# A post-LN attention and fp4 feed-forward block on eight cores: the program rewritten with separable decay, ones inside V, bit-level quantisation and a fused feed-forward

**Trace summary.** How to read it: one execution, slowest core, us unless ns; L and a number is a source line. 1 busy time by engine, 2 the same in 40 slices (tenths; PEclk the granted TensorE clock), 3 DMA queues, 4 the chain that set the end, 5 groups by cost and what they waited for, 6 DMA issues and landing times.

```text
span 3298.8 us, 26073 instructions; the slowest of 8 cores (3253.6 to 3298.8 us)
## 1 busy us (share of the span) xinstructions
PE 1610.1 (49%) x7186; PEld 555.5 (17%) x7186; DVE 2228.2 (68%) x3256; ACT 979.5 (30%) x892; POOL 33.1 (1%) x53
## 2 busy tenths in 40 slices
PE   5887555455554555555550010000027667663298
PEld 2332111111111111111220000000013223221143
DVE  2002877778777777777358878888867888888323
ACT  1112444444444444444351111111112222222022
POOL 0000000000000000000000000000000000000000
PEclk9777556666667666666785555555558888887599
DMA  5110000000000000000251111111100111111344
GB/s 77 26 26 18 18 23 18 22 18 22 18 22 18 20 15 20 16 13 10 72 181 43 40 51 38 39 38 39 38 13 18 38 39 39 45 39 39 114 170 160
DMA packets 91551, 141.19 MB, mean 43 GB/s; under 512 B 59666, under 2 KB 59666, under 8 KB 91410
## 3 DMA queue, kind: packets, MB, share of 16 engines
q1 hardware_dynamic: 76290, 90.76, 8.9%
q0 software_dynamic: 10512, 31.99, 3.8%
q10 hardware_dynamic: 4608, 16.78, 1.3%
HBM read 104.35 MB, written 36.18 MB: 43 GB/s over the span
## 4 chain that ended last, share of the span: by engine, by line
DVE 49%; PE 21%; issue 14%; ACT 8%; DMA 6%; DVEq 1%; SPq 1%; ACTq 0%; POOL 0%; POOLq 0%
DVE SDr L524 13%; ACT PT L536 5%; PE ps_o L922 5%; PE ps_q L328 4%; DVE qc L188 4%; DVE qxn L158 4%; DVE qr L151 4%; PE ps_av L472 2%; PE ps_q L348 2%; DVE qc L178 2%; DVE qm L183 2%; DVE qc L185 2%; DVE qc L160 2%; PE ps_tp L216 2%; DVE qm L173 2%
## 5 line engine op out<-in xcount | busy, mean ns | idle before, releaser
L524 DVE TENSOR_TENSOR SDr<-ps_s,Wd 128x512 f32<-128x512 f32 x1024 | 641.2, 682 | 337.9 <-PE ps_s L498 253.2
L536 ACT ACTIVATE PT<-SDr 128x2048 bf16<-128x2048 f32 x256 | 474.9, 1902 | 474.4 <-DVE SDr L524 426.9
L498 PE MATMUL ps_s<-QT,KT 64*128 64x512 bf16 x1024 | 269.1, 514 | 378.2 <-DVE SDr L524 371.6
L472 PE MATMUL ps_av<-PT,VV 128*64 128x512 bf16 x1024 | 281.3, 541 | 244.5 <-DVE QT L562 244.5
L164 ACT ACTIVATE qcc<-qc 128x1024 bf16<-128x1024 bf16 (+1 forms) x84 | 99.0, 1179 | 882.5 <-DVE qc L160 882.5
L816 PE MATMUL ps_g<-wgT,x1qT 128*128 128x512 bf16 (+1 forms) x768 | 213.6, 432 | 181.0 <-DVE hbuf L835 180.3
L479 PE MATMUL ps_d<-PT,ones 128*64 128x512 bf16 x1024 | 276.4, 531 | 0.0
L216 PE MATMUL ps_tp<-idn,wqo 128*128 128x128 bf16 x352 | 51.4, 291 | 459.6 <-DVE wqo L189 430.8
L498 PEld LDWEIGHTS ps_s<-QT,KT 64*128 64x128 bf16 x1024 | 62.5, 98 | 724.8 <-issue 724.8
L822 PE MATMUL ps_u<-wuT,x1qT 128*128 128x512 bf16 (+1 forms) x768 | 184.4, 387 | 0.0
L922 PE MATMUL ps_o<-wdT,hin 128*128 128x512 bf16 x704 | 154.9, 384 | 2.0 <-DMA x1in<-x_scr 2.0
(11 more groups left out here) (110 smaller groups left out, 2121.2 us busy)
## 6 DMA issues: line engine op xcount, KB each, us to landing
awst<-wd SPq DMA_DIRECT2D x16, 704.0 KB
wst<-wu SPq DMA_DIRECT2D x11, 1024.0 KB
hqT_scr<-hqT POOLq DMA_DIRECT2D x16, 704.0 KB, 3.4
hin<-hqT_scr SPq DMA_DIRECT2D x16, 704.0 KB
xres<-x SPq DMA_DIRECT2D x16, 512.0 KB, 4.1
x_scr<-ra ACTq DMA_DIRECT2D x16, 512.0 KB, 2.8
x1sl<-x_scr SPq DMA_DIRECT2D x8, 1024.0 KB
x1in<-x_scr SPq DMA_DIRECT2D x16, 512.0 KB
```

Source lines behind the costliest of these rows:

```text
L472: p.do("tensor", lambda e, kt=kt, PT=PT, rq0=rq0, h=h: e.matmul(out=ps_av.ap()[rq0:rq0 + 64, :], lhsT=VVa[:, kt, h * 64:(h + 1) * 64], rhs ...
L498: e.matmul(out=ps.ap()[:, b2 * 512:b2 * 512 + QC], lhsT=KTa[rq0:rq0 + 64, hp, kt * 128:(kt + 1) * 128], rhs=QTa[rq0:rq0 + 64, hp, qc * QC: ...
L524: return e.tensor_tensor(out=SDr.ap()[:, s8 * 512:(s8 + 1) * 512], in0=ps.ap()[:, b2 * 512:b2 * 512 + QC], in1=wd_ap, op=ALU.mult)
L536: e.activation(out=PT.ap()[:, 4 * g * QC:(4 * g + 4) * QC], in_=SDr.ap()[:, r8 * 2048:(r8 + 1) * 2048], func=AF.Exp), sA, 1)
```

**Starting point.**

| what | value |
|---|---|
| time (median of 3 runs) | 3274.11 us |
| the profiled execution: span of the slowest core | 3298.8 us |
| spans of the 8 cores | 3253.6 to 3298.8 us |
| busy PE / DVE / ACT | 1610.1 / 2228.2 / 979.5 us |
| attention, roughly 220 to 1560 us | DVE 968 of 1340 us busy, PE 733, ACT 578 |
| 1700 to 2390 us (x1 and weights to fp4) | DVE 552 of 690 us busy, PE 70 |
| 2390 to 2960 us (gate and up) | DVE 462, PE 347 of 570 us |
| one fp4 chain of VectorE, 1024 wide | reduce 1220 ns, scale 195, reciprocal 553, multiply 1225, five of 694, two of 1228, multiply 1225 |

**Task.**

```python
q, k, v = (x @ W.T + b).reshape(B, T, 16, 64)   # for Wq, Wk, Wv
scores = einsum('bqhd,bkhd->bhqk', q, k) * 64 ** -0.5
scores = scores * exp(-alpha * abs(i_q - i_k))  # alpha = 0.01
out = einsum('bhqk,bkhd->bqhd', softmax(scores), v) @ Wo.T + bo
x = layernorm(x + out)

def fp4(x):                                     # blocks of 16 of the last axis
    scale = maximum(max(abs(xb)) / 6, 1e-12)
    return GRID[searchsorted(MID, abs(xb / scale))] * sign(xb) * scale
# GRID 0 .5 1 1.5 2 3 4 6
h = silu(fp4(x) @ fp4(w_gate).T) * (fp4(x) @ fp4(w_up).T)    # 2816 wide
x = layernorm(x + fp4(h) @ fp4(w_down).T)
```

**Modification.** The program is new as a whole; the inputs are laid out differently by the host (x is also given transposed).

- Decay: exp(-alpha|i-j|) is split where the key tile lies wholly on one side of the queries: one factor goes into Q (three scaled copies, made by VectorE from the projection's result), the other into the scale of ScalarE's exp, which reads the scores from PSUM, 1024 columns at a time. Diagonal blocks (D steps) keep a multiplication by a table on VectorE.
- Denominators: V's tiles hold 64 columns of V per head with ones beside them, so one matmul 128 wide gives both. The reciprocals are taken on GpSimd by a power, and go through memory four times.
- Projections: the first head pair's Q and K and the first four heads' V are made first; the rest between the attention steps, V by four heads (256 columns).
- Quantiser: seven VectorE instructions, with the rounding done by an integer add and a mask on the bits.
- The weights' 60 chunks (44 of 1024, 16 of 1408 columns) are quantised by VectorE within attention, transposed by DMA and stored; the loads into the feed-forward's tiles begin in attention's last units.
- Output projection, then for each token tile gate, up and (one tile later) down, with h kept on the chip and transposed by DMA.

In the cut diff below the lines taken away are left out (they are the whole of the kernel above). `op` places an instruction in its engine's queue by its second argument.

```diff
+S_MUL = 2.0 ** 63 / 6.0
+S_MIN = 1e-12 * 2.0 ** 63
+X_MUL = (1.0 - 2.0 ** -24) * 2.0 ** -63
+Q_MUL = 2.0 ** 63
...
+        VW = NTT * 4 * 144
+        Vt = [sb("V0", VW, BF16, O_R1 + 16 * KB), sb("V1", VW, BF16, O_R2)]
+        VV = [v.rearrange("p (k n d) -> p k n d", n=4, d=144) for v in Vt]
...
+        def quant_chain(src, xn, o, F, r, s):
+            nb = F // 16
+            blk = lambda a: a.rearrange("p (b k) -> p b k", k=16)
+            bc = lambda a: a.unsqueeze(2).broadcast_to([128, nb, 16])
+            r, s = r[:, 0:nb], s[:, 0:nb]
+            hi = xn.bitcast(U16)[:, 1::2]
+            u = o.bitcast(U16)
+            k = F / 1024.0
+            return [
+                (1.22 * k, lambda e: e.tensor_reduce(
+                    out=r, in_=blk(src), axis=AX.X, op=ALU.max, apply_absolute_value=True)),
+                (0.22, lambda e: e.tensor_scalar(
+                    out=s, in0=r, scalar1=S_MUL, scalar2=S_MIN, op0=ALU.mult, op1=ALU.max)),
+                (0.56 * k, lambda e: e.reciprocal(out=r, in_=s)),
+                (1.23 * k, lambda e: e.scalar_tensor_tensor(
+                    out=blk(xn), in0=blk(src), scalar=X_MUL, in1=bc(r),
+                    op0=ALU.mult, op1=ALU.mult)),
+                (0.69 * k, lambda e: e.tensor_scalar(
+                    out=u, in0=hi, scalar1=32.0, scalar2=None, op0=ALU.add)),
+                (0.43 * k, lambda e: e.tensor_scalar(
+                    out=u, in0=u, scalar1=0xFFC0, scalar2=None, op0=ALU.bitwise_and)),
+                (1.23 * k, lambda e: e.scalar_tensor_tensor(
+                    out=blk(o), in0=blk(o), scalar=Q_MUL, in1=bc(s),
+                    op0=ALU.mult, op1=ALU.mult)),
+            ]
...
+        def cast_load(a, ac, src, dst, stage, sm):
+            toks = []
+            HW = stage.shape[1] // 2
             for h in range(2):
+                lo = slice(HW * h, HW * h + HW)
+                ld = op(SP, a + 0.1 * h, lambda e, lo=lo: e.dma_start(
+                    out=stage[:, lo], in_=src[:, lo]), sem=sm[h], k=16)
+                for i in range(2):
+                    c = slice(HW * h + HW // 2 * i, HW * h + HW // 2 * (i + 1))
+                    if h == 0:
+                        tk = op(AC, ac + 0.01 * i, lambda e, c=c: e.activation(
+                            out=dst[:, c], in_=stage[:, c], func=AF.Identity), [ld])
+                    else:
+                        tk = op(DV, ac + 0.01 * i, lambda e, c=c: e.tensor_copy(
+                            out=dst[:, c], in_=stage[:, c]), [ld])
+                toks.append(tk)
+            return toks
...
+        iota((0, 384), [[1, 384]], -128, -1)
+        iota((384, 896), [[1, 512]], 0, 0)
+        iota((896, 1408), [[-1, 512]], 511, 0)
+        iota((1408, 1664), [[-1, 256]], 255, 0)
+        iota((1664, 1920), [[1, 256]], 0, 0)
+        iota((1920, 1932), [[128, 12]], 128, -1)
...
+        units = [(hp, qc) for hp in range(NP) for qc in range(NQC)]
+        NU = len(units)
+        def at(u, j):
+            return 16 * u + j
+        steps = {}
+        for u, (hp, qc) in enumerate(units):
+            di = [4 * qc + i for i in range(4)]
+            nd = [("N", k) for k in range(NTT) if k not in di]
+            steps[u] = (nd[0:3] + [("F", di[0], di[1])] + nd[3:6] + [("D", di[0], di[1])]
+                        + nd[6:9] + [("F", di[2], di[3])] + nd[9:12] + [("D", di[2], di[3])])
+        BUF = [(j - (j > 7)) % 2 for j in range(16)]
...
+        first_jobs = []
+        for c in range(NQC):
+            if c < 3:
+                first_jobs.append(("Q", 0, c))
+            first_jobs.append(("K", 0, c))
+            first_jobs += [("V", 0, t) for t in (2 * c, 2 * c + 1)]
+        jobs = {u: [] for u in range(NU)}
+        jobs[0] = [("K", 1, 0), ("K", 1, 1)]
+        jobs[1] = [("K", 1, 2), ("Q", 0, 3)]
+        jobs[2] = [("K", 1, 3), ("Q", 1, 0)]
+        jobs[3] = [("Q", 1, 1)]
+        vj = [("V", g, t) for g in range(1, 4) for t in range(NTT // 2)]
+        for u in range(NU - 2):
+            if 0 < u < 24:
+                n = 2 if u == 3 else 1
+                jobs[u] = vj[:n] + jobs[u]
+                vj = vj[n:]
+            if u < 4:
+                continue
+            if u // 4 + 1 < NP:
+                jobs[u].append(("K", u // 4 + 1, u % 4))
+            jobs[u].append(("Q", (u + 2) // 4, (u + 2) % 4))
...
+                for j in range(16):
+                    h, i = j // 8, j % 8
+                    kk = max(kk, keys[j // 2])
+                    tok = op(TE, kk, lambda e, h=h, i=i: e.matmul(
+                        out=pt[:, 256 * h:256 * h + 256],
+                        lhsT=xT[:, tt // 4, i, ((tt + h) % 4) * 128:((tt + h) % 4 + 1) * 128],
+                        rhs=wvs[g % 2][:, i, :], start=(i == 0), stop=(i == NCT - 1)),
+                        (ft if j == 0 else []) + (list(need[i // 4]) if i % 4 == 0 else []),
+                        signal=j == 15)
+            ke = kk + 0.1
+            if kind == "V":
+                f = dv(ke, 0.69, lambda e: e.tensor_tensor(
+                    out=VV[g // 2][:, tt:tt + 2, 2 * (g % 2):2 * (g % 2) + 2, :].rearrange(
+                        "p t n (h d) -> p t (n h) d", d=72)[:, :, :, 0:64],
+                    in0=pt.rearrange("p (t n d) -> p t n d", t=2, n=4),
+                    in1=bvb[:, g * 256:(g + 1) * 256].rearrange("p (n d) -> p n d", d=64)
+                    .unsqueeze(1).broadcast_to([128, 2, 4, 64]),
+                    op=ALU.add), [tok, t_b])
+                v_tok[(g, tt)] = v_tok[(g, tt + 1)] = f
+            elif kind == "K":
+                f = dv(ke, 0.75, lambda e: e.tensor_scalar(
+                    out=KT[hp % 2][:, c * 512:(c + 1) * 512], in0=pt,
+                    scalar1=bks[:, hp:hp + 1], scalar2=None, op0=ALU.add),
+                    [tok, t_c, slot_last.get(hp - 2)])
+                k_tok[(hp, c)] = f
+            else:
+                if bi == PB:
+                    ke += 2.2
+                qs_ = QR[(4 * hp + c) % 3]
+                old = q_last.get(4 * hp + c - 3)
+                f = op(AC, ke, lambda e: e.activation(
+                    out=qs_[0], in_=pt, func=AF.Identity,
+                    bias=bq8[:, hp:hp + 1], scale=0.125), [tok, t_tab, old])
+                q_tok[(hp, c, 0)] = f
+                for n, ok, st in ((3, True, strM), (1, c > 0, strB), (2, c < 3, strA)):
+                    if ok:
+                        ke += 0.05
+                        f = dv(ke, 0.75, lambda e, n=n, st=st: e.scalar_tensor_tensor(
+                            out=qs_[n], in0=pt, scalar=bqs[:, hp:hp + 1], in1=st,
+                            op0=ALU.add, op1=ALU.mult), [f, old])
+                        q_tok[(hp, c, n)] = f
...
+            if j % 4 == 1:
+                n = b // 2
+                old = sd_exp[n]
+                km = max(k0 + 0.3, old.at + 0.02 if old is not None else -1e9)
+                x0 = 128 * (1 - b % 2)
+                f = dv(km, 0.69, lambda e: e.tensor_tensor(
+                    out=SD[n][:, 512 * (b % 2):512 * (b % 2) + 512].rearrange(
+                        "p (h q) -> p h q", h=2),
+                    in0=dt.rearrange("p (h q) -> p h q", h=2),
+                    in1=toep[:, x0:x0 + 256].unsqueeze(1).broadcast_to([128, 2, 256]),
+                    op=ALU.mult), [tok, t_tab, old, t_bo if u == 0 else None])
+                bfree[DB] = ([f], km)
+                s_tok[(u, 8 * n + 7)] = (f, km)
+            slot_last[hp] = tk
+            q_last[u] = tk
...
+            if st[0] == "D":
+                f = op(AC, k0, lambda e: e.activation(
+                    out=PT[ri], in_=SD[j // 8], func=AF.Exp), need)
+                sd_exp[j // 8] = f
+            else:
+                src = sc_ps[BUF[j]]
+                if st[0] == "N":
+                    m = 4 * qc - st[1] - 1 if st[1] < 4 * qc else st[1] - 4 * qc - 4
+                    scl = (sclB if st[1] < 4 * qc else sclA)[:, m:m + 1]
+                    f = op(AC, k0, lambda e: e.activation(
+                        out=PT[ri], in_=src, func=AF.Exp, scale=scl), need)
+                else:
+                    for i in range(2):
+                        m = 1 - i if j == 3 else i
+                        scl = (sclB if j == 3 else sclA)[:, m:m + 1]
+                        part = lambda t, i=i: t.rearrange("p (h q) -> p h q", h=2)[
+                            :, :, 256 * i:256 * i + 256]
+                        f = op(AC, k0, lambda e, scl=scl, part=part: e.activation(
+                            out=part(PT[ri]), in_=part(src), func=AF.Exp, scale=scl),
+                            need if i == 0 else [], signal=i == 1)
+                free_tok[BUF[j]], free_at[BUF[j]] = [f], k0
...
+            if st[0] == "N":
+                prods = [(h, st[1], 512 * h, 0, 512) for h in range(2)]
+            else:
+                q0 = 256 if j in (3, 15) else 0
```

(187 more changed lines are left out.)

1635 lines of the change are left out of this document (762 added, 873 removed).

**Estimate beforehand.** The prediction bounded each stage by its fullest engine, TensorE in the feed-forward and three evenly full engines in attention. Start 68, attention 700, output projection 80, feed-forward 495 and its start and tail 25 gave 1368, stated as 1370 us, range 1290 to 1510.

**Effect.** New time over old: 0.3996, so faster.

The kernel now takes 1314.08 us (median of 3 runs, lowest 1302.46); the ratio to the kernel before is 0.3996, 95% interval 0.3966 to 0.4027. The profiled execution took 1302.46 us with a span of 1300.9 us on the slowest core.

The account below looks back on a forecast made before the run.

Parts of the forecast that it names:

- Before the change VectorE held attention.: Attention before: VectorE multiplies all 1024 score tiles, 682 ns each, with the two other engines half idle behind it.
- Each stage costs what its fullest engine has to do.: Whole kernel after: remaining work lies on all engines at once, so each stage was costed by its fullest engine; 1368 us.
- Start: Before attention: about 13 MB must arrive before scores run on all keys; 68 us at 173 GB/s, with the last projections.
- Output projection with the drain of attention before it: After attention: 288 matmuls, 63 us, and with the drain before it 80 us.
- Feed-forward with its start and tail: Last stage: 16 tiles set by TensorE, 495 us, and 25 us of start and tail.
- Attention: Attention stage: 32 units of 22 us each, 700 us in all.
- ScalarE 18, TensorE 19, VectorE about 21 us a unit: Attention unit: exps and copies 18 us, about 88 matmuls 19 us, VectorE 20 us plus about 1 us for dependent starts.
- The engines trip each other, 22 us a unit.: Attention: three engines so evenly full trip each other a little, making a unit 22 us.
- TensorE at 220 ns a matmul.: Matmuls of 512 columns: 220 ns each, as the down stage paid at a granted clock of 0.94.
- The feed-forward, 31 us a tile of 128 tokens.: Feed-forward, 16 tiles: TensorE's 132 matmuls, 29 us, set it over VectorE's 25 us; 31 us with stalls.
- the sum of 1368 us: Whole kernel: 68 + 700 + 80 + 495 + 25 us, stated as 1370 us.
- The other side, nothing overlapping at the lower clock.: Whole kernel: no overlap, TensorE at granted clock 0.5, 414 ns a matmul, about 3900 us; slower was given 0.015.

**Why the prediction was right.**

The prediction was 1370 us with a range of 1290 to 1510; the kernel took 1314 us (lowest 1302). The main cause of the gain is that VectorE's work no longer stands on the path. Its busy time fell from 2228 to 1040 us, and what is left runs mostly under TensorE's matmuls. Three runs show it, each on the kernel after with its DMA transposes made plain copies, which alone takes 1302 us:

- With one VectorE product put back on every score tile that now goes straight to exp, the kernel took 1772 us (+470), with VectorE 95% busy in attention.
- With the fp4 chain (VectorE's instructions that round one tile to fp4) made about as long as it was, it took 1826 us (+524), 264 us of it in attention and some 258 us in the feed-forward.
- With the weights' fp4 chains run ahead of attention instead of within it, it took 1696 us (+394).

These don't add up strictly, since each is measured alone in a kernel that has the rest of the change, but their sum of 1388 us against the 1972 us between 3274 and 1302 us suggests that they are the greater part. In stages, attention went from 1303 to 668 us, the 737 us in which x1 and weights were brought to fp4 alone are gone, and the feed-forward went from 841 to 477 us. Doubling the matmuls with V, which adds as many as the separate denominators had, cost 172 us, so the matmuls saved are a second and smaller cause. The start is 60 us for 308, since Q, K and V are now mostly projected within attention; no run measured what that is worth by itself.

**Before the change VectorE held attention.** Right, though its busy share was only 76% there (997 of 1303 us). It stood between TensorE and ScalarE: its product waited 253 us for scores and 78 us for the denominators' matmuls, on top of its own time. With products put back on the new kernel attention took 1137 us for 668, with VectorE 95% busy.

**Each stage costs what its fullest engine has to do.** Right, and this carried the forecast. Start: 68 us forecast, 60 measured. Output projection with the drain of attention before it: 80 forecast, 96 measured. Feed-forward with its start and tail: 520 forecast, 477 measured. Attention: 700 forecast, 668 measured. The start holds a slip: the 13 MB that it loads take 75 us at the 173 GB/s named, not 68. The 60 us measured at 210 GB/s are 12.6 MB, so the amount was right and the rate too low.

**ScalarE 18, TensorE 19, VectorE about 21 us a unit** (attention has 32 units, each a pair of heads by 512 queries). The windows of the kernel after, attention and then feed-forward (busy us of PE, its weight loads, DVE, ACT and POOL, then the granted clock):

```profile
100.00:700.00 600.00, 541.58 (x3048) 206.32 (x3103) 528.27 (x708) 514.33 (x572) 153.83 (x211) 0.99 0.53 136
840.00:1200.00 360.00, 358.76 (x1762) 171.78 (x1761) 308.84 (x358) 81.11 (x137) 39.34 (x83) 1.00 0.36 97
```

So a unit of 20.9 us had 17.9 us of ScalarE, 18.9 of TensorE and 18.4 of VectorE. ScalarE's exp had been priced at 1.03 us and lasted 1126 ns, but three in a row took 3.14 us, so the sum held. VectorE was put 2 to 3 us too high, though its weight chains are 11.8 us a unit by the prices named, and not 11.5. The mask on 16-bit integers took 426 ns and had been counted at 694, which is 0.6 us a unit, and VectorE's instructions overlap at their ends, by 1.0 us a unit (their durations add up to 556 us in the 528 busy). The waits before the chained steps did come to the 1 us allowed.

**The engines trip each other, 22 us a unit.** Right in kind, 1.1 us too much in size. What made VectorE look like the fullest engine was wrong: with six of the seven instructions of each weight chain left out, VectorE's work in attention halved and the kernel took 1292 us, 11 to 15 us less. TensorE is what paces a unit: with its matmuls with V doubled, 7 us more of work, a unit took 5.3 us more. From 300 to 700 us ScalarE waited 43.9 us for scores and TensorE 23.8 us for exps, so ScalarE seems to hold it too, which no run tested by itself.

**TensorE at 220 ns a matmul.** Right in the mean: 219.6 ns over the 704 matmuls of down, and 214 ns if the 18.9 us of a unit are spread over the 88 counted. That price was the same for all; two score matmuls, 64 rows each, took 0.32 us from the first one's start to the next instruction's, not 0.44. A low clock would have broken this step; the granted clock was 0.98 in attention and in the feed-forward, where TensorE was 89 and 96% busy. The clock isn't a cause that stands apart from VectorE's work: with the products put back on VectorE and the same matmuls it was 0.78, and VectorE set the time.

**The feed-forward, 31 us a tile of 128 tokens.** Mis-sized by 2.4 us. Eight matmuls of up start 1.73 us before the next eight of gate, 216 ns each, and between 840 and 1200 us TensorE was busy 358.8 of 360 us, so a tile took 28.6 us. VectorE's 25 us counted the chains of h at 7.2 us and the weights' chains of the same width at 7.6; nothing came of that, since TensorE set the stage. There were no stalls to add:

```profile
1247.63 1.89 PE L1094 MATMUL ps<-wuT,x1qT 128*128 128x512 bf16 x8
1249.36 1.89 PE L1094 MATMUL ps<-wgT,x1qT 128*128 128x512 bf16 x8
```

Against the sum of 1368 us the execution of 1301 us is 67 us short: 38 us are this term over 16 tiles, 32 attention's, 8 the start's and 5 the feed-forward's start and tail; the 16 us missed between attention and gate, where the first tile of x1 and the weights came late, go the other way. The Trainium skill, "TensorE: Matmul & The Clock Gate", section "Wait — 56ns, not 53.3ns?", gives 215.7 ns from start to start for 512 columns at the full clock; the 216 ns of this trace agree.

**The other side, nothing overlapping at the lower clock.** It didn't come near. All stages ran at a granted clock of 0.87 or more, and three engines were 85 to 89% busy at once in attention.

**What to carry to other kernels.**

When stages are each held by another engine, cost the rewritten program by the fullest engine of each stage and add a few per cent for the handing over; here that gave 1368 us for 1302 to 1314. Work on an engine that is busy but not waited for is nearly free, up to the point where it fills: here, six of the seven instructions of each weight chain cost 11 to 15 us inside attention, while the chains run ahead of it cost 394 us. So judge an engine by taking work off it, not by its busy share: here one at 88% cost about 1%. And a wait that ends last may only hide the next one: with the slow transpose gone, TensorE waited for weights instead.

**What the runs showed of the hardware.**

- In attention the granted clock was lower in the runs in which TensorE waited more: 1.00 with TensorE 96% busy (matmuls with V doubled), 0.99 at 90% (the kernel after), 0.89 at 74% (the long fp4 chain), 0.78 at 67% (the products put back), and 0.50 in 320 us without a matmul (chains ahead). Across stages this is no order: the start of the kernel before had 0.81 at 77%.
- The exp with a scale read from a column took 1126 ns for 1024 columns of PSUM, the exp without one took 1068 ns from SBUF, and the plain copy of the kernel before 1025 ns from PSUM. The Trainium skill, "ScalarE: Activation LUTs", section "What ACT_TABLE_LOAD costs", puts each pointer operand at about 93 ns more; the 101 ns between the two reads of PSUM are near that, though their functions differ too and no run changes the operand alone.
- On 16-bit integers the mask took 426 ns for 1024 columns, but the add, whose input is every second value, took 692 ns. The Trainium skill, "VectorE: DVE Perf Modes", section "The perf-mode tier table (the rule you actually need)", gives 693 ns for 2048 columns of bf16 in SBUF in the fastest mode; the 426 ns for half the columns are 80 ns more than half of that, which would be a fixed part, as an estimate from that figure. No run here shows whether the mask is in that mode.
- The DMA transpose of one x1 tile, 4.0 us at the median, took 21.8 us for the first (27.2 us at the most), while the weights for up were loading (273 GB/s moved from 800 to 840 us).
- Two score matmuls of 512 columns and 64 rows each took 0.32 us together, where two of 128 rows took 0.43 us in gate.
